# A six-layer state-space block on eight cores: C products on GpSimd, a ring for B, one block for the start, and 512-wide scans in both halves

### What does this kernel compute?

```python
def _mamba_block(u, W_in, conv_w, conv_b, W_x, W_dt, b_dt, A_log, Dp, W_out):
    xz = u @ W_in                                   # L=512, D=256 -> 2 x ED=512
    xs, z = (xz[..., :ED], xz[..., ED:])
    xc = silu(causal_conv(xs, conv_w) + conv_b)     # 4 taps
    dt, Bm, Cm = split(xc @ W_x)                    # 64, N=16, N=16
    delta = softplus(dt @ W_dt + b_dt)
    dA = exp(delta[..., None] * -exp(A_log))
    dBx = delta[..., None] * Bm[:, :, None, :] * xc[..., None]
    h[t] = dA[t] * h[t-1] + dBx[t]                  # for 512 channels x 16 states
    y = einsum('blen,bln->ble', h, Cm) + Dp * xc
    return (y * silu(z)) @ W_out

for _ in range(6):
    x = x + (_mamba_block(rmsnorm(x, rms_w), ...) + x)
x = layernorm(x) * ln_w + ln_b
# then, once: an mLSTM cross-attention on ctx (4 heads) and a gated FFN with int32 weights
```

### What was edited?

C products of states 0 and 7 (first half) or 0 (second half) are taken on GpSimd in channel layout, from hb and a broadcast copy of C (c_all), and TensorE joins them with 512-wide identity matmuls; these states aren't transposed. The other routes are set for each half: GpSimd's adds get 3 and 5 states (before 7 and 7), the kept route 4 and 5 (before 3), VectorE 7 and 5 (before 6). B comes into a ring of five groups of four states instead of two whole sets. Second-half scans are 512 wide: the state of the second channel block of a pair, times its first decay, is added to the first element (bring, carry_in), and its first decay stays zero. The preparation is merged into the scan block, with a semaphore for each load; conv_diag, d_diag and the z half of w_in are now scaled on GpSimd, and z of the first stage comes 13 slots later. Slots of the tables are moved by up to a few. In the tail some runs of filler matmuls are longer and two are new.

```diff
-                ON_POOL = (1, 2, 4, 5, 7, 9, 10)
-                ON_PE = (8, 13, 14)
+                ON_POOL = ((3, 5, 12), (2, 4, 6, 8, 9))
+                ON_PE = ((1, 9, 13, 14), (1, 7, 12, 14, 15))
+                ON_C = ((0, 7), (0,))
...
-                b_all = sb(s2, "b_all", [P, 2, N, T])
+                RING = 5
+                b_all = sb(s2, "b_all", [P, RING, BN, T])
...
                             for k in range(B_GROUPS):
+                                at = B_GROUPS * s + k
+                                if at >= RING:
+                                    sp.wait_ge(dbx_done, BN * (at - RING + 1))
                                 states = slice(k * BN, (k + 1) * BN)
-                                sp.dma_start(b_all[:, s % 2, states, :], b_dram[states].partition_broadcast(P)).then_inc(b_spread[k], 16)
+                                sp.dma_start(b_all[:, at % RING], b_dram[states].partition_broadcast(P)).then_inc(b_spread[k], 16)
+                            for k, n in enumerate(ON_C[s % HALVES]):
+                                i = c_steps(N * s) + k
+                                if i >= C_RING:
+                                    sp.wait_ge(weighted, i - C_RING + 1)
+                                sp.dma_start(c_all[:, i % C_RING], b_dram[N + n].partition_broadcast(P)).then_inc(c_loaded(i)[0], 16)
...
+                        def join_weighted(s, p, k):
+
+                            pe.wait_ge(weighted, c_steps(N * s) + k + 1)
+                            h = kept[:, len(ON_PE[s % HALVES]) + k].rearrange("p j e -> p (j e)")
+                            pe.matmul(flat(bank("skip", s, p)), ident[:], h[:, 2 * p * T:(2 * p + 2) * T], start=False, stop=False)
...
+                        def weigh(m):
+
+                            s, i = m // N, c_steps(m)
+                            pool.wait_ge(scanned, PAIRS * (m + 1))
+                            pool.wait_ge(*c_loaded(i))
+                            if s:
+                                pool.wait_ge(y_mm, PAIRS * s)
+                            h = kept[:, len(ON_PE[s % HALVES]) + i - c_steps(N * s)].rearrange("p j (c t) -> p (j c) t", t=T)
+                            pool.tensor_tensor(h, hb[:, m % HB], c_all[:, i % C_RING].unsqueeze(1).broadcast_to([P, EC, T]),
+                                               ALU.mult).then_inc(weighted, 1)
...
-                            dve.tensor_tensor_scan(h[:, 0, :], decays[:, 0, :], h[:, 0, :], state[:, 2 * p, n:n + 1], ALU.mult, ALU.add)
-                            dve.tensor_tensor_scan(h[:, 1, :], decays[:, 1, :], h[:, 1, :], state[:, 2 * p + 1, n:n + 1],
-                                                   ALU.mult, ALU.add).then_inc(scanned, 1)
+                            dve.wait_ge(carried, N * (s // HALVES) + n + 1)
+                            dve.tensor_tensor_scan(flat(h), flat(decays), flat(h), state[:, 2 * p, n:n + 1], ALU.mult, ALU.add).then_inc(scanned, 1)
+
+                        def bring(s, k):
+
+                            states = slice(k * BN, (k + 1) * BN)
+                            dve.wait_ge(saved, N * (s // HALVES) + (k + 1) * BN)
+                            dve.wait_ge(first_done, s // HALVES + 1)
...
+                            dve.tensor_tensor(carry[:, :, states], first_decay[:, :, states], state[:, 1::2, states],
+                                              ALU.mult).then_inc(carry_done, 1)
+
+                        def carry_in(m):
+
+                            s, n = m // N, m % N
+                            dve.wait_ge(dbx_done, m + 1)
+                            dve.wait_ge(carry_done, B_GROUPS * (s // HALVES) + n // BN + 1)
+                            first = hb[:, m % HB, 1::2, 0]
+                            dve.tensor_tensor(first, first, carry[:, :, n], ALU.add).then_inc(carried, 1)
...
-                    stay_busy(16)
+                    stay_busy(19)
                     to_channels(Q_BANK, 0, q_tr)
...
-                    stay_busy(8)
+                    stay_busy(11)
                     pe.wait_ge(neg_set, 1)
...
                     max_spread(1)
+                    stay_busy(7, OT_BANK)
...
-                    stay_busy(32)
+                    stay_busy(35)
                     to_channels(X2_BANK, 1, x2_tr)
+                    stay_busy(3)
```

### What did one profiled run look like?

The page is one execution under the profiler, slowest core; times in us unless marked ns, Lnnn a source line. Parts: engine busy times, 40 slices in busy tenths (PEclk is TensorE's granted clock), DMA queues, the critical chain, the costliest instruction groups (busy, mean ns, idle before and its releaser), DMA issues. The chain is left out here.

```text
span 841.1 us, 13443 instructions; the slowest of 8 cores (824.3 to 841.1 us)
## 1 busy us (share of the span) xinstructions
PE 729.8 (87%) x4302; PEld 607.1 (72%) x4302; DVE 699.6 (83%) x1067; ACT 638.4 (76%) x1436; POOL 652.3 (78%) x313
## 2 busy tenths in 40 slices
PE   1748999999989889889898898998988988989998
PEld 0636888888878778777787787886877778854555
DVE  3138799899799998999998999989999899755732
ACT  2258889888879989899899898997998988432320
POOL 2049989889799999999999999999999999520000
PEclk9977888888899999999999999999999999995999
DMA  7040030110400300303003012030030200010000
GB/s 178 3 115 0 15 101 1 54 61 1 113 2 2 114 1 17 98 1 114 3 1 115 1 43 72 1 102 1 2 101 1 75 28 1 2 32 0 1 0 26
DMA packets 19865, 33.58 MB, mean 40 GB/s; under 512 B 7890, under 2 KB 13330, under 8 KB 19796
## 3 DMA queue, kind: packets, MB, share of 16 engines
q1 hardware_dynamic: 17922, 32.67, 14.0%
q10 hardware_dynamic: 1874, 0.05, 0.1%
HBM read 31.99 MB, written 0.72 MB: 39 GB/s over the span
## 5 line engine op out<-in xcount | busy, mean ns | idle before, releaser
L733 POOL TENSOR_TENSOR hb<-dx,b_all 128x1024 f32<-128x1024 f32 x192 | 448.3, 2362 | 1.6
L485 ACT ACTIVATE da<-delta,neg_a 128x256 f32<-128x256 f32 (+1 forms) x768 | 333.6, 474 | 34.1 <-DVE hb L794 22.4
L620 PE MATMUL ht<-ident,hb 128*128 128x128 f32 x1536 | 228.5, 286 | 30.0 <-DVE acc L806 16.0
L789 DVE TENSOR_TENSOR_SCAN hb<-da,hb 128x512 f32<-128x512 f32 x192 | 228.3, 1211 | 16.6 <-ACT da L485 9.2
L620 PEld LDWEIGHTS ht<-ident,hb 128*128 128x128 f32 x1536 | 187.3, 147 | 56.7 <-DVE hb L789 20.4
L748 POOL TENSOR_TENSOR acc_p<-acc_p,scaled 128x1024 f32<-128x1024 f32 x72 | 170.3, 2365 | 8.0 <-ACT scaled L515 8.0
L793 DVE TENSOR_TENSOR_SCAN hb<-da,state,hb 128x256 f32<-128x256 f32 x192 | 140.9, 734 | 3.8 <-POOL hb L733 2.0
L794 DVE TENSOR_TENSOR_SCAN hb<-da,state,hb 128x256 f32<-128x256 f32 x192 | 138.8, 723 | 0.0
L571 PE MATMUL fr<-sq,w_in 128*128 128x256 f32 x384 | 100.2, 403 | 3.3 <-DVE xc L772 2.3
L515 ACT ACTIVATE scaled<-ht,c_tok 128x512 f32<-128x512 f32 x144 | 98.3, 683 | 5.4 <-PE ht L620 5.2
L583 PE MATMUL fr<-xs,conv_diag 128*128 128x256 f32 x384 | 95.5, 394 | 0.0
(11 more groups left out here) (169 smaller groups left out, 829.7 us busy)
## 6 DMA issues: line engine op xcount, KB each, us to landing
b_all<-b_dram SPq DMA_DIRECT2D x48, 512.0 KB, 8.0
w_in<-in_L_attn_W_in SPq DMA_DIRECT2D x1, 1024.0 KB
w_int<-in_L_ffn_w_gate SPq DMA_DIRECT2D x3, 256.0 KB, 10.0
w_int<-in_L_ffn_w_up SPq DMA_DIRECT2D x3, 256.0 KB, 10.1
w_int<-in_L_ffn_w_down SPq DMA_DIRECT2D x3, 256.0 KB, 9.1
x_nat<-in_x SPq DMA_DIRECT2D x1, 512.0 KB, 4.5
w_out<-in_L_attn_W_out SPq DMA_DIRECT2D x1, 512.0 KB
v<-in_ctx SPq DMA_DIRECT2D x4, 128.0 KB, 7.3
```

The source lines that it names most:

```text
L485: last = act.activation(da[:, at % DA, t0, t:], delta[:, s % 2, c, t:], ACT.Exp, scale=neg_a[:, c, n:n + 1])
L620: last = pe.transpose(ht[:, (JB * m + j) % HT, c * P:(c + 1) * P], hb[:, m % HB, c, j * P:(j + 1) * P], ident[:])
L733: pool.tensor_tensor(hb[:, m % HB], dx[:], b_all[:, s % 2, m % N, :].unsqueeze(1).broadcast_to([P, EC, T]), ALU.mult).then_inc(dbx_done, 1)
L789: dve.tensor_tensor_scan(flat(h), flat(decays), flat(h), 0.0, ALU.mult, ALU.add).then_inc(scanned, 1)
```

### How long did it take before?

| | |
|---|---|
| median of 3 runs | 841.78 us (832.67 to 843.03) |
| profiled execution | 842.87 us, span of its slowest core 841.1 us |
| busy | PE 729.8, DVE 699.6, ACT 638.4, POOL 652.3 us |
| cores, granted TensorE clock | 824.3 to 841.1 us, 0.932 to 0.973 |
| first and last residual add (L823) | start at 132.2 and 738.0 us, 12 of them |
| first 512-wide scan (L789) | starts at 58.6 us |
| dx products (L721) | 24 on POOL, 1275 ns each |

### Did it help?

Run time went up by 13.1%.

The changed kernel took 943.6 us (median of 6 runs, 941.4 to 949.1), the kernel before 842.4 us (6 runs, 829.7 to 888.4). The ratio is 1.131 with a 95% interval of 1.122 to 1.141. The prediction was 799 us. In the experiments some medians include executions in which some cores were granted a lower TensorE clock, so the lowest time is given beside them.

The account below looks back on a forecast made before the run. The prediction took GpSimd and VectorE to fill a scan stage of about 55.1 us, with TensorE and ScalarE close behind. From 841.8 us it took 28 (stages), 11 (start) and 4 (tail), giving 799 us, range 784 to 817.

Parts of the forecast that it names:

- The step that failed: Second-half stage on VectorE: 16 carry additions and four carry products take back about 2 us, an estimate, of 4.5 saved.
- The sum: Whole kernel: 841.8 us less 28 for the stages, 11 for the start and 4 for the tail gives 799 us.
- VectorE's scans: Second-half stages: 32 scans of 1.15 us replace 64 of 0.65 us (41.3 us), saving 4.5 us.
- GpSimd's load: Scan phase: GpSimd's products and adds fall to 49.8 us (first half) and 52.2 us (second half), 3.5 us less on average.
- The period: Scan stage: with four engines near 50 of 52 us, 55.1 us falls to 52.8; 12 x 2.3 is 28 us.
- The rival: Stages: C products queued on GpSimd and a busier TensorE at clock 0.8 restore 55 us; 830 us remain; no separate chance.
- Start and tail: Preparation: first scan at 58.6 us comes 10 to 12 us earlier; tail: more filler matmuls lift the clock, 4 us on average.
- The range: Whole kernel: the time lies between 784 and 817 us, around 799 us.
- the chance of 0.01 for slower: Whole kernel: slower was given 0.01, beside 0.92 for faster by over 2% and 0.07 for within 2%.

### Why was the prediction wrong?

**The main cause.** The carry operations on VectorE (96 additions and 24 products that bring the saved state of the second channel block into the 512-wide scan) read both of their tensors from SBUF, and such an operation stands until the GpSimd operation in flight is over (once it stood through the next one too). The 96 carry additions took 1044 ns each for two elements in a partition, 100.3 us, and the 24 carry products 34.1 us, all on the engine that was full already. The stage went from 55.1 to 64.9 us. Added to the kernel before, with no waits and no use, 96 additions with both inputs in SBUF cost 86 us (844.0 to 930.1 us); with one input in PSUM they took 146 ns each in the middle, and the kernel 858.5 us (lowest 843.3 against 836.1). With the carry operations left out, the changed kernel took 824.3 us against 835.0 for the kernel before.

The Trainium skill, page "SBUF — State Buffer", section "Who interferes with whom", states that "A DVE instruction with two SBUF inputs contends with a GpSimd instruction that reads SBUF". The trace agrees: with GpSimd busy the additions end where its operation of 2.36 us ends, and with GpSimd idle they take 0.13 to 0.16 us.

**The step that failed.** The sum put "about 2" us, as an estimate, on the 16 carry additions and four carry products of a second-half stage. They took 134.4 us over six such stages, 22.4 us each, eleven times as much. The estimate priced the operations by their size. The cost was the wait, and the sum held none. No row of the profile before could give their price, since every VectorE operation there in the scan phase has an operand in PSUM (da, ht or fr). That, beside a GpSimd that is hardly ever idle (1.6 us before its 192 B products), was what to read.

**VectorE's scans.** The sum saved 4.5 us in a second-half stage with 32 scans of 1.15 us in place of 64 of 0.65. From one 512-wide second-half scan to the next operation it is 1.19 us (373.50 to 374.69 us), a saving of 41.3 - 38.1 = 3.2 us. The mechanism was right, and the term measured 3.2 us against the forecast 4.5.

**GpSimd's load.** Its work fell as counted: from 652.3 to 622.2 us busy, with some 10 us of preparation new on it (conv_diag 6.1, d_diag 2.3, w_in 1.4, neg_a 0.4), so 40 us over 12 stages, 3.4 us each against a forecast of 3.5. It brought the stage down little by itself: with the second-half scans put back to 256 and the routes left as changed, a core at clock 0.962 took 54.1 us a stage against 54.4 in the kernel before at 0.967, and VectorE was busy 53.0 of 55 us on average.

**The period.** The sum took a stage from 55.1 to 52.8 us. With the carry operations left out the kernel took 810.1 us in its profiled execution and 53.6 us a stage. Cores of the kernel before at a like clock took 54.4 us (residual adds from 127.2 to 725.0 us on core 0). So even with free carry operations the gain would have been 12 x 0.8, some 10 us, and not 12 x 2.3 = 28. The load fell by more than the period: at a clock of 0.99 over the 11 stages the fullest engine of the kernel before was busy 568.2 of 597.8 us (GpSimd, core 0), and the fullest one without the carry operations 551.7 of 586.1 us (TensorE, core 2). The sum left about 0.8 us between a stage and its fullest engine, and the traces have 2.7 and 3.1. Which wait makes them up isn't shown.

**The rival.** The prediction's rival was that C products stand in GpSimd's queue and a TensorE with more work, at a low clock, holds the stage at 55 us. The first half didn't happen: GpSimd was idle for 3.9 us in all before its 18 C products. The second is real but small beside the main cause: TensorE's work grew by 1.7 us a stage at the same clock (533.4 to 551.7 us over 11), and with the scans put back to 256, where the clock was granted at 0.79, it was busy 53.8 of 55 us.

**Start and tail.** The first scan started at 50.0 us in place of 58.6, 8.6 us earlier where 11 were forecast, so the mechanism held. The first residual add came only 3.9 us earlier (128.3 against 132.2 us) in the changed kernel, and at 116.6 to 119.4 us, against 127.0 to 132.2, with the carry operations left out. The tail gained nothing to speak of (102.9 against 103.1 us behind the last residual add), where 4 us were forecast: with more filler matmuls the clock was still granted at 0.58 in the stretch 875 to 885 us, where TensorE was busy throughout.

**The range.** Even with the carry operations left out the median was 824.3 us, above the upper end of 817; two of its five executions, 810.1 and 813.1 us, lie in the range. The times fit a fuller TensorE that pays more for a lowered clock, though other executions and chips stand side by side here: without the carry operations a core took 861.9 us at 0.86 and 806 at 0.96, 56 us for 0.10 of clock, and the kernel before 880 at 0.83 and 827 at 0.97, 53 us for 0.14. And the chance of 0.01 for slower had no ground: an operation of a kind that the profile before doesn't hold was put on the fullest engine, and its price was a guess.

### What carries over to other kernels?

Before adding even the smallest VectorE operation beside a busy GpSimd, look at where its tensors lie: with both in SBUF it can cost what is left of the GpSimd operation in flight (here 1.0 us on average for two elements in a partition), with one in PSUM about 0.15 us. A count of elements doesn't price it. And when four engines are each busy for nine tenths of a stage, freeing 3.5 us on one of them is worth what the next one leaves, here 0.3 us (54.4 to 54.1 us a stage).

### What did the runs show of the hardware that was not expected?

- The wait is counted as busy time of the VectorE operation. So the idle column shows nothing (2.5 us before all 96 carry additions), the slices show a full engine, and only the spread of the durations, 130 to 2346 ns, tells.
- The wait can be longer than one GpSimd operation: a carry product that started 0.5 us before the end of one stood through all of the next too, 2826 ns.
- GpSimd isn't slowed in turn: its B products took 2360 ns on average with and 2362 ns without the additions.
- A 512-wide scan that starts from a column of SBUF took 1269 ns against 1210 for one that starts from the constant zero, and 1.19 against 1.15 us from start to start.
- A one-column scalar_tensor_tensor with a PSUM tensor, an SBUF tensor and an SBUF scalar took 190 to 220 ns, a two-column tensor_tensor with a PSUM input 128 to 161 ns.
